# Chunk exponents of a product-key memory from one TensorE pass, with the scores spread by DMA

## The diff under test

The two passes that make the sums of a chunk become one pass of 120 rows: three parts of the 32 first scores that the chunk uses (96 rows) and three parts of 8 second scores (24 rows). This needs 16 different moving tiles an item, where there were five. GpSimd splits into three full-width tiles, TensorE turns three of them (and the rank tile), ScalarE copies them to a staging tile, and the SyncE queue writes this to DRAM in 6 DMAs and reads it back in 4, each part of a first score to 8 places, each part of a second score to one place in each half. The rows of the table and the rank matrix are put in the matching order. An item has 4 turns where it had 6.

```diff
-        pick_a, pick_b = s.sb("pick_a", [P, P], BF16), s.sb("pick_b", [P, 8, P], BF16)
+        pick_e = s.sb("pick_e", [120, 2, P], BF16)
...
-        src_a, src_d = s.sb("src_a", [TP, TILES, P], BF16), s.sb("src_d", [TP, TILES, 2, KEYS], BF16)
-        src_b = s.sb("src_b", [TP, TILES, 4, 112], BF16)
-        mov_a = [s.sb(f"mov_a{p}", [P, TK], BF16) for p in range(2)]
+        parts, src_d = s.sb("parts", [TP, TILES, 3, P], BF16), s.sb("src_d", [TP, TILES, 2, KEYS], BF16)
+        staged = s.sb("staged", [P, 3, TK], BF16)
         mov_d = [s.sb(f"mov_d{p}", [P, TK], BF16) for p in range(2)]
-        mov_b = [s.sb(f"mov_b{p}", [P, 4, TK], BF16) for p in range(2)]
+        mov_e = [s.sb(f"mov_e{p}", [120, 8, 2, TK], BF16) for p in range(2)]
+        firsts = nc.dram_tensor("me_firsts", (2, 3, 32, TK), BF16).ap()
+        seconds = nc.dram_tensor("me_seconds", (8, 3, 8, TK), BF16).ap()
...
+            def spread_scores(m, b):
+
+                sp.wait_ge(block_kept, 4 * m + 3)
+                for part in range(3):
+                    sp.dma_start(firsts[:, part], staged[0:KEYS, part, :]).then_inc(scattered, 16)
+                for part in range(3):
+                    sp.dma_start(seconds[:, part], staged[KEYS:P, part, :]).then_inc(scattered, 16)
+                sp.wait_ge(scattered, 96 * m + 96)
+                for half in range(2):
+                    sp.dma_start(mov_e[b % 2][0:96, :, half, :],
+                                 firsts[half].rearrange("a i t -> (a i) t").unsqueeze(1).to_broadcast([96, 8, TK])) \
+                        .then_inc(spread, 16)
+                    sp.dma_start(mov_e[b % 2][96:120, :, half, :], seconds.rearrange("g a x t -> (a x) g t")) \
+                        .then_inc(spread, 16)
...
+                for b in range(BLOCKS):
+                    if more and b == BLOCKS - 1:
+                        pieces(h + 1, (0, 1))
+                    if b < BLOCKS - 1 or more:
+                        spread_scores(BLOCKS * h + b + 1, b + 1)
+                    if more and b == BLOCKS - 1:
+                        pieces(h + 1, (2, 3))
...
+                st.done(nc.gpsimd.tensor_copy(part[1][:, :, lo], rest0[:]))
+                st.then(nc.gpsimd.tensor_copy(part[0][:, :, hi], moved[:]))
+                st.done(nc.gpsimd.tensor_tensor(part[2][:, :, lo], rest0[:], part[1][:, :, lo], ALU.subtract))
+                st.then(nc.gpsimd.tensor_tensor(rest1[:], moved[:], part[0][:, :, hi], ALU.subtract))
                 pool.sem_inc(waited_p, 1)
-                st.then(nc.gpsimd.tensor_copy(src_b[:, :, :, 80:96], rest1[:].rearrange("p t (q i) -> p t q i", q=4)))
-                nc.gpsimd.tensor_tensor(src_b[:, :, :, 96:112], rest1[:].rearrange("p t (q i) -> p t q i", q=4),
-                                        src_b[:, :, :, 80:96], ALU.subtract).then_inc(split_ready, 1)
+                st.then(nc.gpsimd.tensor_copy(part[1][:, :, hi], rest1[:]))
+                nc.gpsimd.tensor_tensor(part[2][:, :, hi], rest1[:], part[1][:, :, hi], ALU.subtract) \
+                    .then_inc(split_ready, 1)
...
-                if c % 8 == 0:
-                    pe.wait_ge(block_kept, 6 * m + 2 + c // 8)
+                if c == 0:
+                    pe.wait_ge(spread, 64 * m + 64)
                 reach(pe, exped, k - 1)
-                nc.tensor.matmul(e_bank[:, c % 2, 0:TK], pick_a[:], mov_a[b % 2][:], start=True, stop=False)
-                nc.tensor.matmul(e_bank[:, c % 2, 0:TK], pick_b[0:112, c % 8, :], mov_b[b % 2][0:112, c // 8, :],
-                                 start=False, stop=True).then_inc(e_made, 1)
+                nc.tensor.matmul(e_bank[:, c % 2, 0:TK], pick_e[:, c % 2, :], mov_e[b % 2][:, c // 4, c // 2 % 2, :],
+                                 start=True, stop=True).then_inc(e_made, 1)
...
-                    if part == 0:
-                        rows, src = P, src_a[:, t, :]
-                    elif part == 5:
-                        rows, src = P, src_d[:, t].rearrange("p s k -> p (s k)")
-                    else:
-                        rows, src = 112, src_b[:, t, part - 1, :]
-                    ins = nc.tensor.matmul(dst[0:rows, TP * t:TP * t + TP], src, eye[:], start=True, stop=True)
+                    src = parts[:, t, part, :] if part < 3 else src_d[:, t].rearrange("p s k -> p (s k)")
+                    ins = nc.tensor.matmul(dst[:, TP * t:TP * t + TP], src, eye[:], start=True, stop=True)
...
-                if blocks and 16 <= c < 28 and c % 2 == 0:
+                if blocks and 16 <= c < 24 and c % 2 == 0:
...
+                act.wait_ge(block_made, 4 * m + part + 1)
                 if part == 0:
-                    rows, dst = P, mov_a[b % 2][:]
-                elif part == 5:
-                    rows, dst = P, mov_d[b % 2][:]
-                else:
-                    rows, dst = 112, mov_b[b % 2][0:112, part - 1, :]
-                act.wait_ge(block_made, 6 * m + part + 1)
-                nc.scalar.copy(dst, src[0:rows, 0:TK]).then_inc(block_kept, 1)
+                    reach(act, scattered, 96 * m)
+                dst = staged[:, part, :] if part < 3 else mov_d[b % 2][:]
+                nc.scalar.copy(dst, src[:, 0:TK]).then_inc(block_kept, 1)
...
-    out["memory"] = memory.reshape(8, 32, P, 2 * C).transpose(0, 2, 1, 3)
+    out["memory"] = memory.reshape(8, 8, 2, 4, 2, 32, 2 * C).transpose(0, 3, 5, 1, 4, 2, 6).reshape(8, P, 32, 2 * C)
```

More of the change, by code:

```diff
@@ L1412, in memory_attention @@
         wq_in, wo_in = s.sem("wq_in"), s.sem("wo_in")
+        scattered, spread = s.sem("scattered"), s.sem("spread")
         e_made, d_made, exped, masked, used = (s.sem(n) for n in ("e_made", "d_made", "exped", "masked", "used"))
@@ L1442, in outputs, with pieces, body @@
                 sp.dma_start(wo[:], A["L1_ffn_Wo"][bass.ds(h, 1)].rearrange("h d c -> (h d) c")).then_inc(wo_in, 16)
+            def spread_scores(m, b):
[11 more added lines that the diff above has]
+                        .then_inc(spread, 16)
+            def pieces(h, two):
+                for p in two:
+                    sp.wait_ge(used, CHUNKS * BLOCKS * h - CHUNKS + 8 * p + 8)
+                    table_piece(h, p)
+            def body(h, more=True):
+                for b in range(BLOCKS):
[5 more added lines that the diff above has]
+                        pieces(h + 1, (2, 3))
+                if more:
+                    sp.wait_ge(q_made, BLOCKS * (h + 1))
+                    projections(h + 1)
+                    sp.wait_ge(out_made, 2 * BLOCKS * (h + 1))
+                    outputs(h + 1)
             for p in range(4):
@@ L1447, in _ @@
             outputs(0)
[L1448 to L1455, removed]
+            spread_scores(0, 0)
+            with sp.Fori(0, HEADS - 1) as h:
+                body(h)
+            body(HEADS - 1, more=False)
         @block.gpsimd
@@ L1459, in _ @@
             st = Steps(pool, steps_p)
-            for t in (pick_a, pick_b, pick_d, eye, future):
+            for t in (pick_e, pick_d, eye, future):
                 st.done(nc.gpsimd.memset(t[:], 0.0))
@@ L1463, in _ @@
             st.then(nc.gpsimd.iota(ramp_i[:], pattern=[[0, TILES], [1, TOP]], base=0, channel_multiplier=0))
[L1464 to L1472, removed]
-            for part in range(3):
-                st.then(nc.gpsimd.affine_select(out=pick_b[:], in_=pick_b[:], compare_op=ALU.not_equal, fill=1.0,
-                                                base=-KEYS - 16 * part, pattern=[[-1, 16], [0, KEYS]],
+            for part in range(3):
+                st.then(nc.gpsimd.affine_select(out=pick_e[:], in_=pick_e[:], compare_op=ALU.not_equal, fill=1.0,
+                                                base=-32 * part, pattern=[[0, 8], [-1, 32]], channel_multiplier=1))
+                st.then(nc.gpsimd.affine_select(out=pick_e[:], in_=pick_e[:], compare_op=ALU.not_equal, fill=1.0,
+                                                base=-96 - 8 * part, pattern=[[-1, 8], [0, 32]],
+                                                channel_multiplier=1))
@@ new lines, in _ @@
+            for q in range(2):
+                half = pick_d[:].rearrange("p (g q j) (r i) -> p q g j r i", g=8, q=2, r=4)[:, q] \
+                    .rearrange("p g j r i -> p g (j r) i")
+                st.then(nc.gpsimd.affine_select(out=half, in_=half, compare_op=ALU.not_equal, fill=1.0,
+                                                base=-32 * q, pattern=[[0, 8], [0, 8], [-1, 32]],
+                                                channel_multiplier=1))
+                st.then(nc.gpsimd.affine_select(out=half, in_=half, compare_op=ALU.not_equal, fill=1.0,
+                                                base=-KEYS, pattern=[[-8, 8], [-1, 8], [0, 32]],
@@ L1483, in split @@
             def split(m, parity, st):
-                mine, quarters = sims[parity], [TP, TILES, 4, 16]
-                wide = [TP, TILES, KEYS]
+                mine = sims[parity]
```

(39 more changed lines are left out.)

## The program it belongs to

```python
sim = einsum('pbnhd,pkhd->pbnhk', q, pk_keys)          # 8 heads, 2 sides, 64 keys a side
scores, idx = top_k(sim, 16)
score = scores[0][..., :, None] + scores[1][..., None, :]
final_scores, pk_idx = top_k(score, 16)                # 16 of the 64*64 memory rows
w = softmax(final_scores)
k = einsum('bnhk,bnhkd->bnhd', w, keys_table[ind])     # 4096 rows a head
v = einsum('bnhk,bnhkd->bnhd', w, values_table[ind])
# then causal attention over q, k, v in each head, and a projection
```

## The kernel as it stood

| what | before |
|---|---|
| time, median of 3 runs | 7114.36 us (7106.7 to 7115.19) |
| time of the profiled execution | 7114.61 us, span 7112.8 us |
| TensorE busy over the span | 5569.4 us, 78% |
| VectorE, ScalarE, GpSimd busy | 5162.5, 2476.5, 1419.0 us |
| TensorE busy, 3000 to 5500 us | 495 to 500 us of each 500 |
| VectorE busy, the same windows | 390 to 398 us of each 500 |
| granted TensorE clock, the same windows | 0.99 to 1.00 |
| chunks made from 4000 to 4500 us | 278 |
| exclusive or of ranks (L1827), four an item | 1637 ns mean |

### Its profile

How to read it: one execution, slowest core, us unless ns; L and a number is a source line. 1 busy time by engine, 2 the same in 40 slices (tenths; PEclk the granted TensorE clock), 3 DMA queues, 4 the chain that set the end, 5 groups by cost and what they waited for, 6 DMA issues and landing times. The chain is left out here.

```text
span 7112.8 us, 111585 instructions
## 1 busy us (share of the span) xinstructions
PE 5569.4 (78%) x34553; PEld 3201.6 (45%) x34553; DVE 5162.5 (73%) x13435; ACT 2476.5 (35%) x5808; POOL 1419.0 (20%) x1111
## 2 busy tenths in 40 slices
PE   2433333344659999999999999999999978977868
PEld 1100013222534444444444444444444458866767
DVE  8798998655668777777777787877777745546653
ACT  3312110000224444444444444444444432323333
POOL 2242330477021111111112111111111100002000
PEclk6555555577769999999999999999999965568979
DMA  0000000000000000000000000000000000000000
GB/s 6 2 0 0 0 0 17 3 5 4 2 14 1 4 10 1 14 1 1 13 1 13 1 1 14 1 4 11 1 13 1 1 9 4 4 7 5 0 11 6
DMA packets 38646, 36.29 MB, mean 5 GB/s; under 512 B 29234, under 2 KB 32244, under 8 KB 37748
## 3 DMA queue, kind: packets, MB, share of 16 engines
q1 hardware_dynamic: 28916, 27.72, 1.4%
q0 software_dynamic: 9216, 2.08, 0.5%
HBM read 28.35 MB, written 1.43 MB: 4 GB/s over the span
## 5 line engine op out<-in xcount | busy, mean ns | idle before, releaser
L1538 PE MATMUL me_kv<-me_weight,me_table 128*128 128x484 f32 x4096 | 2081.8, 590 | 17.8 <-DVE me_weight L1818 10.2
L1818 DVE SCALAR_TENSOR_TENSOR me_weight<-me_d_bank,me_raw 128x484 f32<-128x484 f32 x2048 | 1348.7, 659 | 767.0 <-issue 377.5
L1715 ACT ACTIVATE me_raw<-me_e_bank 128x484 f32<-128x484 f32 x2048 | 1174.0, 573 | 1543.2 <-PE me_e_bank L1521 1529.1
L1538 PEld LDWEIGHTS me_kv<-me_weight,me_table 128*128 128x128 f32 x4096 | 694.3, 190 | 231.4 <-issue 88.7
L1520 PE MATMUL me_e_bank<-me_mov_a,me_pick_a 128*128 128x484 bf16 x2048 | 756.0, 369 | 14.1 <-ACT me_raw L1715 9.6
L1521 PE MATMUL me_e_bank<-me_mov_b,me_pick_b 112*128 112x484 bf16 x2048 | 759.8, 371 | 0.0
L1529 PE MATMUL me_d_bank<-me_mov_d,me_pick_d 128*128 128x484 bf16 x2048 | 755.6, 369 | 0.3 <-DVE me_weight L1818 0.3
L605 PE MATMUL ma_banks<-ma_bc_parts,ma_pick 96*128 96x484 bf16 x512 | 229.0, 603 | 489.9 <-DVE ma_state L764 414.6
L1488 POOL TENSOR_TENSOR me_shift<-me_lowest,me_log_total 121x4 f32<-121x4 f32 x64 | 13.7, 215 | 2956.2 <-ACT me_log_total L1740 2956.2
L1521 PEld LDWEIGHTS me_e_bank<-me_mov_b,me_pick_b 112*128 112x128 bf16 x2048 | 200.5, 98 | 634.0 <-issue 634.0
L1827 DVE TENSOR_TENSOR me_match<-me_code,me_step 121x2048 int16<-121x2048 int16 x256 | 419.0, 1637 | 0.1
(11 more groups left out here) (642 smaller groups left out, 9461.5 us busy)
## 6 DMA issues: line engine op xcount, KB each, us to landing
me_table<-in_memory SPq DMA_DIRECT2D x32, 512.0 KB, 3.8
gw_src_rows<-src_table,gw_src_at POOLq DMA_INDIRECT x144, 2.4
gw_dst_rows<-dst_table,gw_dst_at POOLq DMA_INDIRECT x144, 2.3
gt_dst_i<-in_L_ffn_edge_index SPq DMA_DIRECT2D x1, 1024.0 KB, 5.1
gt_src_i<-in_L_ffn_edge_index SPq DMA_DIRECT2D x1, 1024.0 KB, 7.4
re_plain<-in_L_ffn_W SPq DMA_DIRECT2D x2, 512.0 KB
pw_xT<-in_xT SPq DMA_DIRECT2D x1, 1000.0 KB, 4.6
out<-h SPq DMA_DIRECT2D x1, 968.0 KB
```

Source lines behind the costliest of these rows:

```text
L1538: ins = nc.tensor.matmul(kv[:, b % 2, 0:TK], table[:, c, :], weight[:, c % 4, :], start=(c == 0), stop=(c == CHUNKS - 1))
L1715: nc.scalar.activation(raw[:, c % 4, :], e_bank[:, c % 2, 0:TK], ACT.Exp).then_inc(exped, 1)
L1818: nc.vector.scalar_tensor_tensor(out=weight[:, c % 4, :], in0=d_bank[:, c % 2, 0:TK], scalar=15.5, in1=raw[:, c % 4, :], op0=ALU.is_le, op ...
```

## Measured

New time over old: 1.0296, so slower.

| what | before | after |
|---|---|---|
| time, median | 7114.77 us (4 runs) | 7323.65 us (7315.11 to 7331.07, 4 runs) |
| ratio to before, 95% interval | | 1.0296 (1.0278 to 1.0313) |
| span of the profiled execution | 7112.8 us | 7325.2 us |

The kernel became 3% slower, though TensorE's busy time fell from 5569.4 to 5267.6 us.

The account below looks back on a forecast made before the run. TensorE was taken as the limit: 57.6 us an item, less 7.2 for passes and turns, plus 1.2 for VectorE and 2.7 of DMA wait, gives 54.3; over 64 items 211 us less, some 10 us for the first: 6900 us, 6730 to 7090.

Parts of the forecast that it names:

- the removed passes and turns: On TensorE: one of three bf16 passes per chunk and two of six turns to token columns go, saving 7.2 us an item.
- VectorE, full in the chunks in which it also ranks: First nine chunks: VectorE is busy 5.88 of 6.00 us, so TensorE's gain there mostly becomes waiting; 1.2 us of loss kept.
- The relief that the prediction named but did not price: GpSimd's shorter split may relieve VectorE a little; no size was given.
- 10.0 us of the DMA chain are covered: Between third kept part and next item's first chunk: 12.2 us in the trace before, cut to 10.0 by shorter chunks.
- The chain takes 12.7 us: Two DMA trips between third kept part and next item's first chunk: 12.7 us, so TensorE waits some 2.7 us an item.
- Issue on SyncE: Issuing the DMAs of the two trips: 1 us within the 12.7 us.
- The trip out: Stores of the parts to DRAM: 384 packets take 1.3 us, plus about 1.9 us for landing.
- the trip back: Reads from DRAM to the moving tiles: 1920 packets take 6.6 us, plus about 1.9 us for landing.
- The packets: DMA rows out and back, priced at 55 ns each from the hardware queue's 28,916 packets on 16 engines.
- the sum: Time per item: 57.6 - 7.2 + 1.2 + 2.7 = 54.3 us, 3.3 us less, times 64 = 211 us.
- the way to slower: Ten DMAs take 20 us or more, TensorE waits 10 us an item, clock may fall: about 7300 us; slower, chance 0.18.
- The likeliest case: Whole kernel: faster by over 0.2%, chance 0.78, with 6900 us predicted.

## Afterwards

### Why the prediction missed

The main cause of the outcome: TensorE waits in each of the 64 items for the moving tiles to come back from DRAM. The chain from the third copied part to the first sums takes 18.7 us and only 10.1 us of it is covered, so TensorE idles 8.4 us an item, and its lower clock behind the gap costs 2.4 us more (means over 46 items). With that wait alone taken away, all ten DMAs still running, the kernel took 6677.77 us instead of 7323.65 us, against 7114.77 us before. In the items that do not touch a change of head (from the last block of one head to the first of the next) the change saves 7.1 us on TensorE and loses 11.0 us.

Point by point, with the sizes of an item in those items:

- **TensorE is the limit there, and the removed passes and turns are worth 7.2 us an item.** Right. Without the wait such an item takes 49.78 us where it took 56.85: 7.1 us, 0.20 us in each of the 32 chunks and 0.27 us more for each of the two turns to token columns. The predicted length of an item, 57.6 us, was a mean that also held the changes of head.
- **VectorE, full in the chunks in which it also ranks, would cost 1.2 us of that.** It did not. The ranking chunks became 0.20 us shorter like all others (the fourth chunk went from 2.58 to 2.37 us). The relief that the prediction named but did not price was there too: the exclusive or beside GpSimd's split takes 1373 ns in the kernel without the wait and 1637 ns before. The few that ran beside no GpSimd instruction took 1.2 us in both kernels. Whether VectorE would have held TensorE back without this relief was not tested.
- **10.0 us of the DMA chain are covered.** Right: 10.1 us in the trace.
- **The chain takes 12.7 us, so TensorE waits 2.7 us.** This is the step that failed: the chain takes 18.7 us and the wait is 8.4 us. Issue on SyncE was put at 1 us and took 5.3: 0.5 to 0.6 us for each of six stores, 0.3 to 0.5 us for each of four reads, one behind the other. The trip out was put at 3.2 us and took 4.3, the trip back at 8.5 us and took 9.1. The packets were priced nearly right, from a mean of 55 ns that held other transfers: with 1344 of the 1920 rows cut, the way back was 5.7 us shorter, 4.2 ns a row, which is 68 ns on one of 16 engines. The price of issuing ten DMAs serially was not. Storing each part as soon as it was copied, with nothing else changed, took 2.3 us of issue and 1.7 us of landing out and brought the kernel to 7061.78 us.
- **The clock stood at nothing in the sum** and was named only in the way to slower. It belonged in the sum: the first three chunks after the gap take 6.09 us instead of 3.67, and a window over two of them shows a granted clock of 0.50.
- **What the right size of the wait would have given.** With the read cut to 576 rows the wait is 2.6 us, which is what was forecast, and the kernel took 6895.24 us, where about 6900 us was forecast. That the two agree so closely is luck: the 1.2 us kept for VectorE did not come, and the clock took 1.3 us that nobody had counted.
- **The way to slower** had this mechanism: DMAs of 20 us or more, 10 us of wait, a lower clock, about 7300 us. That is close to what came (18.7 us, 8.4 us, 7323.65 us). Of its two reasons, issue on one queue was the large one and the small rows the lesser. It had the smaller chance. The likeliest case rested on the sum with the small issue term, and the range, 6730 to 7090 us, did not reach the result.

Two pages of the Trainium skill bear on this. "DMA: Bandwidth & Descriptors", section "Issuing engines are not separate DMA queues", says that the time a sequencer needs to initiate a DMA is usually small relative to the DMA itself. Here it is not small: six issues took 3.4 us together, beside 4.3 us until their data had landed, and the measurement decides. "TensorE: Matmul & The Clock Gate", Part 1, says that the throttled state is the default and that activity releases it. This trace agrees: the clock was at the lower level when TensorE resumed after 8.4 us of idle, and at 1.00 again about 3 us later in that item, later still in most others.

### What to carry to other kernels

Price a DMA hop on the path as a chain: serial issues on the queue (0.3 to 0.6 us each here), the landing that the next DMA waits for, the issues of the way back, then the rows; and set it against the time from the last input to the first use. Everything that need not wait for the last input should be issued before it: here that moved the kernel from 3% slower than before to 0.7% faster. Where the engine that waits is TensorE, add what its clock costs when it resumes, here 1.3 to 2.4 us a gap. Read such a cost over many items: the one item looked at first showed 1.3 us where the mean is 2.4. And compare items of the same kind, because a few unusual ones, here those at the changes of head, move a mean: they made 50.63 us of 49.78 in the kernel without the wait, and a clock price of 2.4 us look like 1.5.

### What the runs showed of the hardware

Stores to DRAM given together landed later than the last pair alone: 4.3 us against 2.6 us after the last issue, with the same 60.5 KB in each. In the changed kernel with 1344 of the 1920 rows of the read back cut, gaps on TensorE of 2.3 to 3.7 us had a lower clock behind them in 48 of the items 3 to 64. The other 14 items, with gaps of 2.2 to 2.8 us, kept the full clock, so the length of the gap alone does not decide it. In one item with a gap of 2.9 us the clock was still 1.00 in the gap and fell in the first chunk after it (first two rows). In an item that kept its clock the first two chunks took 2.45 us (last row). The columns: length, busy us of TensorE, its weight load, VectorE, ScalarE and GpSimd, granted clock, DMA share, GB/s.

```profile
4233.50:4236.40 2.90, 0.05 (x1) 0.00 (x0) 0.00 (x0) 0.00 (x0) 0.00 (x0) 1.00 1.00 245
4236.40:4240.00 3.60, 3.59 (x8) 1.62 (x9) 1.28 (x2) 2.40 (x11) 0.27 (x2) 0.60 0.06 23
...
4129.40:4131.90 2.50, 2.46 (x9) 1.17 (x10) 1.12 (x2) 1.97 (x10) 0.00 (x0) 1.00 0.00 0
```

The clock of the gap is 1.00, that of the 3.6 us of work behind it 0.60. So the price of such a gap stands in the rows after it, not in the gap.
